# Experts that begin with eight complete tiles while the last token groups are still being placed

## What was changed

- The experts' loads and engine programs become a class whose methods are called from within attention's programs. Their buffers in SBUF and PSUM lie in attention's (raw and split w1, patches, w_qkv).
- All four w1 splits are made at step 4; GpSimd's first product waits until all four are stored, since the last two splits lie in its buffers.
- A table of the first 8 expert tiles is made on VectorE at steps 101 and 102, from the places that 12 of the 14 groups have filled: only tiles that are full by then. The first two tiles' rows are loaded as soon as the scatters of tiles 0 to 83 have landed.
- The loops end at step 107, with tiles 0 to 88 scattered. The other nine tiles are scattered in portions of 2, 3, 3 and 1 in expert tiles 0 to 3. The last group is ranked and placed between the up and down products of expert tile 0.
- The table of the other 28 expert tiles is made in three parts after expert tiles 1, 2 and 3; pads are filled behind the loads of expert tile 2.
- The products with v of the last two attention tiles move from GpSimd to VectorE, and the output projections of the last four go one step later, with the transposed sums in two PSUM buffers in turn.

```diff
+EARLY_GROUPS = 12
+EARLY = 8
+SEGMENTS = 2 * E
...
-    SPLIT_IN = {4: (0, 1), N // 128 + 7: (2, 3)}
+    SPLIT_IN = {4: range(E)}
...
+    BY_VECTOR = (N // 128 - 2, N // 128 - 1)
+    TAIL = N // 128 - 4
...
-            for t in range(N // 128 + SCATTER_AT):
+            for t in range(N // 128 + H1_AT + 1):
                 step(t // STEPS, t % STEPS)
...
@@ sync
-            sp.wait_ge(table_done, 3)
-            for e in range(E):
-                row = sp.value_load(fill_i[0:1, e:e + 1], min_val=0, max_val=ALL_ROWS - TILE)
-                sp.dma_start(dram["rows"][bass.ds(row, TILE), :].rearrange("(p i) d -> p i d", p=128),
-                             pad[:]).then_inc(padded, 16)
-            sp.wait_ge(w_stored, 32 * E)
-            sp.wait_ge(w2_stored, 48 * E)
+            sp.wait_ge(w_stored, 16 * E)
+            sp.wait_ge(w2_stored, 48 * E)
+            sp.wait_ge(early_done, 2)
             expert = expert_of(sp, c, 0)
             load_part(sp, c, dram, 0, expert)
             load_w2(sp, c, dram, 0, expert)
-            sp.wait_ge(padded, 16 * (SPARE + E))
+            for u, done in enumerate(scattered):
+                sp.wait_ge(done, 16 * ((EARLY_GROUPS + 1 - u // GT) // 2))
+            for j in range(2):
+                ex.load_rows(sp, j, first_row_of(sp, c, j))
+            expert = expert_of(sp, c, 1)
+            load_part(sp, c, dram, 1, expert)
+            load_w2(sp, c, dram, 1, expert)
+            ex.load_tile(sp, 2, 0)
+
+            sp.wait_ge(fill_set, 1)
+            for e in range(E):
+                row = sp.value_load(fill_i[0:1, e:e + 1], min_val=0, max_val=ALL_ROWS - TILE)
+                sp.dma_start(dram["rows"][bass.ds(row, TILE), :].rearrange("(p i) d -> p i d", p=128),
+                             pad[:]).then_inc(padded, 16)
+            for j in range(3, EARLY):
+                ex.load_tile(sp, j, j % 2)
+
+
+            sp.wait_ge(table_done, 2)
+            for done in scattered:
+                sp.wait_ge(done, 16 * (GROUPS // 2))
+            sp.wait_ge(padded, 16 * (SPARE + E))
+            with sp.Fori(EARLY // 2, TILES // 2) as i:
+                for u in range(2):
+                    ex.load_tile(sp, i * 2 + u, u)
...
@@ tensor, behind the loop
+            ex.transposes(pe, 0, 0)
+            ex.up(pe, 0, 0)
+            rank(GROUPS - 1)
+            ex.transposes(pe, 1, 1)
+            pe.wait_ge(base_done, GROUPS)
+            pe.wait_ge(slot_done, GROUPS)
+            ex.down(pe, 0, 0)
+            ex.tensor(pe)
...
@@ vector, in the step
+                if i * STEPS + u == N // 128 + SCORE_AT:
+                    early(1)
...
+                if i * STEPS + u == N // 128 + SCORE_AT - 1:
+                    early(0)
+                t = At(i, u, AV_AT)
+                if t.there and t.tile in BY_VECTOR:
...
+                    last.then_inc(value_done, 1)
...
@@ vector, behind the loop
+            ex.stats(dve, 0, 0)
+            ex.normal(dve, 0, 0)
+            ex.split(dve, 0, 0)
+            ex.stats(dve, 1, 1)
+            last = At(0, N // 128 - 1, 0)
+            for part in range(5):
+                choose(last, part)
+            ex.normal(dve, 1, 1)
+            for part in range(3):
+                put(last, part)
+            nc.vector.tensor_copy(fill_i[:], c["next_row"][0:1, :]).then_inc(fill_set, 1)
+            ex.split(dve, 1, 1)
+            ex.finish(dve, 0, 0)
+            for j in range(1, 4):
+                ex.stats(dve, j + 1, (j + 1) % 2)
+                ex.normal(dve, j + 1, (j + 1) % 2)
+                ex.split(dve, j + 1, (j + 1) % 2)
+                ex.finish(dve, j, j % 2)
+                table(j - 1)
+            ex.vector(dve)
...
@@ gpsimd, in the step and behind the loop
+                    if t.tile == 0:
+
+                        pool.wait_ge(w_stored, 16 * E)
...
+                if i * STEPS + u == N // 128 + H1_AT:
+                    ex.normal_pool(pool, 0, 0)
...
+            ex.normal_pool(pool, 1, 1)
+            late = {0: range(SCATTERED, N // 128 - GT), 1: range(N // 128 - GT, N // 128 - 4),
+                    2: range(N // 128 - 4, N // 128 - 1), 3: range(N // 128 - 1, N // 128)}
+            for j in range(4):
+                if j:
+                    ex.normal_pool(pool, j + 1, (j + 1) % 2)
+                for tile in late[j]:
+                    scatter(At(0, tile, 0))
+                ex.write(pool, j, j % 2)
+            ex.pool(pool)
```

More of the change, by code:

```diff
@@ L329, in attend @@
         over = sb("over", [1, E, LEAST_TILES])
-        tiles_to = sb("tiles_to", [1, E])
         tiles_of = sb("tiles_of", [1, E])
         index = sb("index", [1, TILES])
[L333 to L338, removed]
+        until = sb("until", [1, SEGMENTS, SEGMENTS])
+        jump = sb("jump", [1, SEGMENTS])
+        to_expert = sb("to_expert", [1, SEGMENTS])
+        complete = sb("complete", [1, E, EARLY])
+        complete_rows = sb("complete_rows", [1, E, EARLY])
+        segment = sb("segment", [1, SEGMENTS])
+        begin = sb("begin", [1, SEGMENTS + 1])
+        upto = sb("upto", [1, SEGMENTS, SEGMENTS])
+        ends = sb("ends", [1, SEGMENTS])
+        moved = sb("moved", [1, SEGMENTS])
+        ended = sb("ended", [1, TILES - EARLY, SEGMENTS])
+        ended_t = sb("ended_t", [1, TILES - EARLY, SEGMENTS])
+        shifted = sb("shifted", [1, TILES - EARLY])
         expert_i, row_i, fill_i = c["expert_i"], c["row_i"], c["fill_i"]
@@ L486, in step @@
                             at = (k * HEADS + n) * 128
-                            mm = nc.tensor.matmul(p_yT[:, k, 0:128], av_prod[t.two][:, at:at + 128],
+                            mm = nc.tensor.matmul(sums_in(t)[:, k, 0:128], values(t)[:, at:at + 128],
                                                   c["ident"][:], is_transpose=True,
@@ L490, in step @@
                     mm.then_inc(yt_done, 1)
+                output(At(i, u, OUT_AT + 1), True)
                 t = At(i, u, PLACE_AT)
                 if t.there and t.last:
[L494 to L504, removed]
+                    rank(t.group)
                 t = At(i, u, QKV_AT)
@@ L518, in step, with rank, output @@
                     mm.then_inc(qkv_done, 1)
[L519 to L527, removed]
-            loop(pe, step)
+                output(At(i, u, OUT_AT), False)
+            def rank(group):
+                pe.wait_ge(chosen_done, group + 1)
+                wait(pe, base_done, group)
+                flat = chosen_b[:].rearrange("p j e -> p (j e)")
+                for j in range(GT):
+                    nc.tensor.matmul(p_rank[:, j * E:GT * E], (c["ones_b"] if j else c["before"])[:],
+                                     flat[:, 0:(GT - j) * E], start=j == 0, stop=j == GT - 1,
+                                     skip_group_check=True)
+                for j in range(GT):
+                    mm = nc.tensor.matmul(p_rank[:, GT * E:(GT + 1) * E], c["ones_b"][:], chosen_b[:, j, :],
+                                          start=j == 0, stop=j == GT - 1, skip_group_check=True)
+                mm.then_inc(rank_done, 1)
+            def output(t, behind):
+                if not t.there or (t.tile >= TAIL) != behind:
+                    return
+                pe.wait_ge(yt_copied, t.tile + 1)
+                wait(pe, h1_done, t.tile)
+                for k in range(2):
+                    mm = nc.tensor.matmul(p_o[:, 0:DG], yT[:, k, :], c["WoT"][:, k, :],
+                                          start=k == 0, stop=False)
+                mm = nc.tensor.matmul(p_o[:, 0:DG], c["ident"][:], h0_sb[t.u][:], start=False, stop=True)
+                mm.then_inc(out_done, 1)
+            loop(pe, step)
+            ex.transposes(pe, 0, 0)
[6 more added lines that the diff above has]
+            ex.tensor(pe)
         @block.scalar
@@ new lines, in _, with then, tiles @@
+            done = [0]
+            def then(ins):
+                done[0] += 1
+                ins.then_inc(table_step, 1)
+                dve.wait_ge(table_step, done[0])
+            def tiles(segments, first, count):
+                then(nc.vector.tensor_tensor(
+                    upto[:, 0:segments, 0:segments], until[:, 0:segments, 0:segments],
+                    segment[:, 0:segments].unsqueeze(1).broadcast_to([1, segments, segments]), ALU.mult))
+                then(nc.vector.reduce_sum(ends[:, 0:segments], upto[:, 0:segments, 0:segments], AX.X))
+                then(nc.vector.tensor_tensor(
+                    ended[:, 0:count, 0:segments],
+                    index[:, first:first + count].unsqueeze(2).broadcast_to([1, count, segments]),
+                    ends[:, 0:segments].unsqueeze(1).broadcast_to([1, count, segments]), ALU.is_ge))
@@ new lines, in early @@
+            def early(part):
+                next_row = c["next_row"][0:1, :]
+                if part == 0:
+                    dve.wait_ge(iota_set, 8)
+                    dve.wait_ge(base_done, EARLY_GROUPS)
```

(147 more changed lines are left out.)

434 lines of the change are left out of this document (192 added, 242 removed).

## The computation

```python
h = tokens(images, W, b)                        # [12544, 768] @ [768, 192]
y = layernorm(h)
q, k, v = split(y @ W_attn.T)                   # 12 heads, q and k in two halves of 8
y = (softmax(q1 @ k1 * s) - lam * softmax(q2 @ k2 * s)) @ v      # 12 x 12 for every token
h = h + y * (1 - LAMBDA_INIT) @ W_out.T
x = layernorm(h)
expert = argmax(softmax(x @ gate_w + gate_b - gate_center))      # one of 4 for each token
out = h + (gelu(x @ w1[expert] + b1[expert]) @ w2[expert] + b2[expert])
```

## The kernel as it stood

| what | us |
|---|---|
| median of three runs (lowest, highest) | 1241.64 (1241.33, 1243.53) |
| the profiled execution, its time | 1240.77 |
| the profiled execution, its span | 1238.8 |
| PE busy in 400 to 500 (attention) | 96.99 of 100 |
| DVE, POOL busy in 400 to 500 | 97.42, 94.88 |
| PE busy in 760 to 800 (hand-over), granted clock | 5.67 of 40, 0.59 |
| PE busy in 900 to 1000 (experts), granted clock | 100.00 of 100, 1.00 |
| one DVE product of 128x2304 (line 627), mean of 98 | 2.550 |
| the products with v of one tile on POOL (line 800), two instructions | 2 x 2.277 |

### Profiler output for the unedited kernel

One profiled execution on the slowest core, in us unless ns is written; L12 is line 12 of the kernel. 1 busy time (PEld: TensorE's weight loads), 2 busy tenths in 40 slices (PEclk: granted clock), 3 DMA queues, 4 the chain that ended last, 5 costly groups with the idle time before them and its releaser, 6 DMA issues.

```text
span 1238.8 us, 24056 instructions
## 1 busy us (share of the span) xinstructions
PE 1125.1 (91%) x7728; PEld 1097.4 (89%) x7728; DVE 902.0 (73%) x1261; ACT 632.1 (51%) x2007; POOL 874.1 (71%) x851
## 2 busy tenths in 40 slices
PE   4789999999999999999999964299999999999995
PEld 3689999999999999999999963299999999999995
DVE  2699999999999999999999994244444444444441
ACT  0557666666666666666666641133343343333431
POOL 1177899999999999999999998335444454454452
PEclk9999999999999999999999987599999999999998
DMA  9872022031120220202200003777777777777770
GB/s 267 248 149 90 5 103 103 17 104 50 67 106 15 107 103 15 106 26 91 105 16 14 14 17 132 244 236 240 236 243 261 257 241 256 259 242 251 256 244 4
DMA packets 72209, 171.64 MB, mean 139 GB/s; under 512 B 23774, under 2 KB 45610, under 8 KB 67520
## 3 DMA queue, kind: packets, MB, share of 16 engines
q1 hardware_dynamic: 62240, 151.07, 37.5%
q0 software_dynamic: 9888, 19.54, 4.5%
HBM read 142.64 MB, written 31.68 MB: 141 GB/s over the span
## 4 chain that ended last, share of the span: by engine, by line
POOL 52%; PE 36%; issue 4%; DVE 2%; DMA 1%; ACT 1%; POOLq 0%; SPq 0%; DVEq 0%; ACTq 0%
POOL at_av_prod L800 34%; PE experts_p_oe L1096 17%; PE experts_p_he L1083 15%; POOL rows L814 8%; POOL at_weight L791 3%; POOL at_rstd L773 3%; PE experts_p_te L1072 2%; POOL at_rstd_h L773 2%; PE at_p_h L468 1%; DVE at_qk_prod L627 1%; POOL at_veps L771 1%; POOL at_shift L784 1%; DVE at_score L656 1%; DMA rows<-at_rows,at_slot 1%; PE at_p_yT L487 0%
## 5 line engine op out<-in xcount | busy, mean ns | idle before, releaser
L800 POOL TENSOR_TENSOR at_av_prod<-at_weight,at_qv 128x1536 f32<-128x1536 f32 x196 | 442.1, 2277 | 3.9
L627 DVE TENSOR_TENSOR at_qk_prod<-at_qv,at_p_qkv 128x2304 f32<-128x2304 f32 x98 | 249.9, 2550 | 14.8 <-ACT at_qv L604 9.4
L656 DVE TENSOR_REDUCE at_score<-at_qk_prod 128x288 f32<-128x2304 f32 x98 | 249.7, 2548 | 1.3
L1057 ACT ACTIVATE experts_hT<-experts_p_he,w 128x384 f32<-128x384 f32 x216 | 125.7, 582 | 231.4 <-PE experts_p_he L1083 226.7
L991 POOL DMA_INDIRECT out<-experts_y_out,experts_token x108 | 109.7, 1016 | 186.1 <-DVE experts_y_out L1038 177.3
L487 PE MATMUL at_p_yT<-ident,at_av_prod 128*128 128x128 f32 x1764 | 212.3, 275 | 13.0 <-POOL at_av_prod L800 12.9
L468 PE MATMUL at_p_h<-WT,x_sb 128*128 128x196 f32 x1176 | 214.5, 333 | 4.3 <-PEq L132 2.9
L1096 PE MATMUL experts_p_oe<-w,experts_hT 128*128 128x192 f32 x1296 | 216.6, 326 | 0.0
L487 PEld LDWEIGHTS at_p_yT<-ident,at_av_prod 128*128 128x128 f32 x1764 | 197.4, 143 | 14.7 <-POOL at_av_prod L800 14.7
L1096 PEld LDWEIGHTS experts_p_oe<-w,experts_hT 128*128 128x128 f32 x1296 | 209.8, 190 | 0.0
L1083 PE MATMUL experts_p_he<-experts_xn_part,w_part 128*128 128x384 f32 x1080 | 200.9, 344 | 1.8 <-DVE experts_xn_part L1026 1.8
(11 more groups left out here) (143 smaller groups left out, 1500.6 us busy)
## 6 DMA issues: line engine op xcount, KB each, us to landing
w_part<-w_part SPq DMA_DIRECT2D x36, 1536.0 KB, 6.5
x_sb<-xT SPq DMA_DIRECT2D x84, 448.0 KB
w<-w_rows SPq DMA_DIRECT2D x36, 675.0 KB, 3.9
experts_x_in<-rows SPq DMA_DIRECT2D x36, 288.0 KB, 3.3
experts_x_in<-rows SPq DMA_DIRECT2D x36, 103.5 KB, 3.1
w_part<-at_w_high SPq DMA_DIRECT2D x4, 768.0 KB, 4.7
w_part<-w SPq DMA_DIRECT2D x4, 768.0 KB, 6.4
w_rows<-w SPq DMA_DIRECT2D x4, 576.0 KB, 12.7
```

The lines of the kernel that those rows point to most:

```text
L627: nc.vector.tensor_tensor(qk_prod[:], q.broadcast_to([128, HEADS, HEADS, DV]), k, ALU.mult).then_inc(qk_done, 1)
L656: nc.vector.reduce_sum(score[t.parity][:, t.two * HEADS:(t.two + 1) * HEADS] .rearrange("p h k s -> p (h k s)"), qk_prod[:].rearrange("p ( ...
L800: last = nc.gpsimd.tensor_tensor(piece.rearrange("p (k h d) -> p k h d", k=HEADS, h=h1 - h0), w[:, :, h0:h1].broadcast_to(shape), v.unsque ...
L1057: nc.scalar.activation(hT[:, m, :], p_h[(KH * u + m) % 4][:, 0:TILE], ACT.Gelu, bias=b1[u][:, m:m + 1]).then_inc(gelu_done, 1)
```

## Timing with the edit

The kernel now needs 1.8% less time.

| | before | after |
|---|---|---|
| median (lowest to highest), us | 1241.49 (1241.05 to 1243.53), 4 runs | 1219.70 (1219.69 to 1220.77), 4 runs |
| ratio, 95% interval | | 0.9818 (0.9803 to 0.9833) |
| span of the profiled execution, us | 1238.8 | 1217.9 |
| first expert matmul at, us | 799.85 | 772.33 |
| from it to the end of the span, us | 438.95 | 445.57 |

The kernel is 21.8 us faster by the medians, 20.9 by the profiled spans. The last two rows of the table part the 20.9: the experts begin 27.5 us earlier, and 6.6 of that is lost again behind their first matmul.

The account below looks back on a forecast made before the run. No engine was taken to bound the kernel where the change acts, but a chain of dependencies between attention and experts. 1241.6 - 35 + 4 = 1210.6; predicted 1210 us, 8 times in 10 between 1201 and 1223.

Parts of the forecast that it names:

- 35 us earlier: Between attention and experts: first expert matmul at about 764.8 instead of 799.85, moving the end by about as much.
- 4 us against it: Losses set against the gain: last group's ranking 1, late table 2, pads, late scatters and a slower start 1.
- hand-over chain: From tile 83's scatter at 744.52: 6.45 until seen, 0.8 register loads, 4.9 for rows, 8.1 to first expert matmul.
- early table: End of attention: last softmax weights perhaps 2 later than 744.3 behind this table; output projection ends near 758.
- 4.9 until the rows are in: Between attention and experts: the first expert rows land 4.9 us after the register loads.
- The start: Start of attention: four weight stores must land before the first product at 62.17; they end near 65.
- GpSimd should recover most of that: Attention after the start: GpSimd makes up most of the delay from the four stores before it has scatters.
- Pads and late scatters: Pads and late scatters, together with a slower start, cost 1 us.
- The ranking of the last group: Between up(0) and down(0) of the experts: ranking the last group costs 1 us.
- The late table: First expert tiles: its three parts on VectorE, ahead of a tile's statistics, cost 2 us.

## Afterwards

### Why the prediction was right in direction and 10 us too hopeful

The main cause of the gain is the one that was forecast. The experts no longer wait for the last scatters: with the early begin alone undone the kernel took 1238.57 us, against 1219.70 with it and 1241.5 to 1241.7 before. So about 19 of the 22 us are the early begin, and everything else in the change together brings about 3.

The prediction was 1210 (1201 to 1223), and the measured 1219.70 lies inside. It put the first expert matmul 35 us earlier and set 4 us against it. Measured are 27.5 us (799.85 to 772.33) and 6.6 us, by the profiled spans. Of the 7.5 us that are missing from the 35, attention, which runs 4.2 late, and the slower rows, 4.9, make 9.1, less about 1.5 by which other links were shorter. The other 2.6 were lost in the first expert tiles beyond the 4 allowed.

- **The hand-over chain was right in its sum but for one link, and partly by luck.** The forecast hung the first rows on the scatter of tile 83: 7.25 us from its issue to that of the rows (6.45 until it is seen, 0.8 for register loads), and 5.85 came. But SyncE was not waiting for that scatter; it was released by the early table, which was ready at 751.4, and then issued the weights of the first tile ahead of the rows. With the rows issued first they followed the same scatter by 3.8 us. So 6.45 was too long for the scatter, and the table, which this chain gave no price, made up for it. From the landed rows to the first matmul 8.1 were forecast and 7.98 came.
- **The link that failed was "4.9 until the rows are in".** It took 9.8, because the weights of that tile, 2.2 MB, were issued 1.6 to 2.1 us ahead of the rows. In the kernel before they were issued 5.8 to 6.4 us ahead, while the last scatters were landing, and the rows took the 4.9. With the rows issued first, and nothing else changed, the rows took 5.5 us and the kernel 1213.97. The Trainium skill, page "DMA: Bandwidth & Descriptors", section "Queues, rings and completion order", says that each DMA engine takes the descriptors of one queue in order; the two durations, 9.8 and 5.5 us, agree with that.
- **The start was mis-sized and put down to the wrong thing.** The prediction looked at the four weight stores and allowed under 1 us. No wait for the stores shows: the first product with v follows the softmax weights at once. What cost 4.2 us were the two added splits: beside them GpSimd's first rstd took 2.57 us instead of 0.73, and its first shift 1.73 instead of 0.20. With two splits instead of four and the same bytes stored the kernel took 1214.70; it leaves out the splits of experts 2 and 3, so it shows the price and is no repair. The Trainium skill, page "SBUF — State Buffer", section "Who interferes with whom", says that a VectorE instruction with two SBUF inputs contends with a GpSimd instruction that reads SBUF, and that the port pair they share is an exclusive lock. The trace agrees for the shift, which ended 0.05 us behind the subtraction of the fourth split, an instruction with two such inputs. The rstd ended 0.05 us behind that split's first instruction, which has one, so that sentence alone does not cover it.
- **"GpSimd should recover most of that" was wrong.** All of attention had been delayed, and VectorE, at 97.4% busy there, has nothing to recover with: its first score product came 4.2 us late (44.63 to 48.83) and its last score sum was still 4.2 late (735.68 to 739.85).
- **The first expert tiles: the parts were named, and one was priced far too low.** Pads and late scatters got a share of 1 us and cost about 5: GpSimd stood up to 4.34 us for a DMA that landed late, then issued 4 us of scatters, then its output writes, and only then the rstd that TensorE's next tile needs. Moving the same scatters into the wait gave 1214.30, and moving the pads three tiles later gave 1215.44; from the first expert matmul to the end these two took 439.9 and 440.8 us, against 445.57 in the kernel after and 438.95 before. Moving the pads to an earlier gap, where the DMA engines were full as well, gave 1221.66, no gain. The ranking of the last group was given 1 and took about that (779.00 to 780.35 on TensorE). The late table was given 2, which is of the right size: ahead of expert tile 5 TensorE waits 1.77 us behind its third part, 0.91 and 0.92 when the stall ahead of tile 4 was gone, and 1.94 with the early begin undone. No run moved that table, so its share is read from the chain and not tested.
- **The early table was priced too low as well.** It was given 2 us ahead of the last softmax weights. Its first compare alone took 4.54 us beside two GpSimd products, and the weights existed at 752.4 instead of the forecast 746.3, 4.2 of it from the start. So attention's last output projection ended at 764.7 and not near 758. In the kernel after the late rows (764.35) hide this; with the rows issued first, the first expert matmul follows that projection. A table without that stall was not tried by itself, so its own share stays open. Nor was it tried what issuing the rows first and moving the scatters are worth together.

### What to carry to other kernels

When a hand-over is started early, loads that used to be long done come to stand just ahead of the ones it waits for: issue first what the next step uses first, here the rows and not the weights. Before small work is moved into another engine's program, follow that program in order through one period, with its longest wait, and issue the new work inside the wait rather than behind it. And a split or a compare moved to a stage where its own engine has time is not free, if the engine that it slows there is on the path.

### What the runs showed of the hardware that was not expected

- A VectorE compare of 32 numbers, both inputs in SBUF, took 4.54 us: it began at 744.09, two GpSimd products ran back to back from 744.11 to 748.57, and it ended at 748.63. It did not get in between the two. In the six runs with other edits it took 4.50 to 4.53 us beside the same two products.
- GpSimd instructions of two numbers a partition grew from 0.73 to 2.57 us and from 0.20 to 1.73 us beside VectorE instructions of 1536 numbers a partition.
- An indirect write of output rows, which lands in 3.1 us by the median of the kernel before, took 6.9 us with the DMA engines at a share above 1.0 (787.39 to 794.26, with the pads issued early).
- TensorE's granted clock was 0.64 in 42 to 46 us, behind an idle stretch of 4.44 us. In the kernel before the idle stretch at that place was 2.14 us, and the clock behind it (39 to 42 us) was 1.00.
